# Pairwise field products: the next tile's fields loaded in four pieces behind stores 1 to 4

**Trace summary.** How to read it: one execution, slowest core, us unless ns; L and a number is a source line. 1 busy time by engine, 2 the same in 40 slices (tenths; PEclk the granted TensorE clock), 3 DMA queues, 4 the chain that set the end, 5 groups by cost and what they waited for, 6 DMA issues and landing times.

```text
span 760.0 us, 12323 instructions
## 1 busy us (share of the span) xinstructions
PE 668.9 (88%) x3776; PEld 581.3 (76%) x3776; DVE 645.2 (85%) x815; ACT 248.5 (33%) x416; POOL 174.1 (23%) x147
## 2 busy tenths in 40 slices
PE   5777779979898998989899898989989898998995
PEld 4555668868787887878788787878878787887884
DVE  5999879978798987978899787989879787997996
ACT  7545323313232332323223232323323232332320
POOL 3312122312222231222223122222312222231220
PEclk9767899999999999999999999999999999999998
DMA  5798699999999999999999999999999999999998
GB/s 200 285 367 280 264 337 404 343 418 378 376 419 359 426 338 426 388 383 414 349 426 349 423 387 378 419 356 426 340 422 391 383 420 349 426 347 425 401 416 368
DMA packets 41566, 285.15 MB, mean 375 GB/s; under 512 B 4624, under 2 KB 4752, under 8 KB 39632
## 3 DMA queue, kind: packets, MB, share of 16 engines
q1 hardware_dynamic: 39744, 278.41, 91.3%
q0 software_dynamic: 1808, 6.55, 2.9%
HBM read 24.90 MB, written 260.05 MB: 375 GB/s over the span
## 4 chain that ended last, share of the span: by engine, by line
PE 44%; DVE 26%; DMA 19%; issue 9%; ACT 1%; DVEq 0%; SPq 0%
PE products L349 36%; DVE staging L389 22%; DMA out<-staging 19%; PE flip_bank L326 8%; DVE w_parts L374 4%; ACT w_parts L277 1%; DMA w_raw<-w 0%; DVEq L385 0%; ACT left L268 0%; SPq L213 0%; ACT x_high L263 0%; SPq L202 0%
## 5 line engine op out<-in xcount | busy, mean ns | idle before, releaser
L389 DVE TENSOR_TENSOR staging<-products,x_sb 128x640 f32<-128x640 f32 (+15 forms) x784 | 604.0, 827 | 100.0 <-DMA out<-staging 50.5
L349 PE MATMUL products<-w_parts,left 128*128 128x512 f32 (+7 forms) x2752 | 606.0, 366 | 79.0 <-DVE staging L389 67.6
L349 PEld LDWEIGHTS products<-w_parts,left 128*128 128x128 f32 x2752 | 469.8, 199 | 159.6 <-DVE staging L389 55.3
L268 ACT CAST left<-flip_bank 128x512 fp32r<-128x512 f32 x256 | 150.3, 587 | 490.9 <-PE flip_bank L326 490.8
L235 POOL TENSOR_TENSOR x_low<-x_sb,x_high 128x512 f32<-128x512 f32 x128 | 166.2, 1299 | 513.4 <-ACT x_high L263 513.4
L326 PE MATMUL flip_bank<-ident,x_high 128*128 128x128 f32 x512 | 105.9, 290 | 5.4 <-POOL x_low L235 5.4
L326 PE MATMUL flip_bank<-ident,x_low 128*128 128x128 f32 x512 | 104.0, 287 | 0.0
L263 ACT CAST x_high<-x_sb 128x512 fp32r<-128x512 f32 x128 | 79.7, 623 | 1.3 <-DMA x_sb<-x 1.2
L326 PEld LDWEIGHTS flip_bank<-ident,x_high 128*128 128x128 f32 x512 | 66.6, 147 | 12.3 <-issue 5.4
L326 PEld LDWEIGHTS flip_bank<-ident,x_low 128*128 128x128 f32 x512 | 68.6, 149 | 0.0
L374 DVE TENSOR_TENSOR w_parts<-w_raw,w_parts 64x1024 fp32r<-64x1024 f32 x31 | 41.2, 1328 | 8.3 <-ACT w_parts L277 7.3
## 6 DMA issues: line engine op xcount, KB each, us to landing
out<-staging SPq DMA_DIRECT2D x256, 992.0 KB, 5.2
x_sb<-x SPq DMA_DIRECT2D x15, 1024.0 KB, 8.1
w_raw<-w POOLq DMA_DIRECT2D x12, 512.0 KB, 4.5
w_raw<-w SPq DMA_DIRECT2D x3, 512.0 KB, 6.3
x_sb<-x SPq DMA_DIRECT2D x1, 896.0 KB, 5.5
w_raw<-w POOLq DMA_DIRECT2D x1, 256.0 KB, 4.8
x_sb<-x SPq DMA_DIRECT2D x1, 128.0 KB, 2.4
```

Of the source, the lines that this page charges most:

```text
L268: nc.scalar.copy(left[:, m % LEFTS, :, :], flip_bank[m % 2][:, :, :]).then_inc(left_set, 1)
L349: done = nc.tensor.matmul(products[k % PSLOTS][:, place * E:(place + cut) * E], left[:, i // 2 % LEFTS, 2 * part + i % 2, :], w_parts[:, p ...
L389: done = nc.vector.tensor_tensor(staging[:, at * E:(at + n) * E], products[k % PSLOTS][:, place * E:(place + n) * E], x_sb[buf][:, j * E:( ...
```

**Starting point.**

- median of 3 runs: 760.01 us (759.97 to 760.92)
- profiled execution, its span: 760.0 us
- TensorE matmul busy: 668.9 us (88%)
- VectorE busy: 645.2 us (85%)
- ScalarE busy: 248.5 us (33%)
- GpSimd busy: 174.1 us (23%)
- DMA: 285.15 MB, mean 375 GB/s
- SyncE's and the other hardware queue's packets: 91.3% of 16 DMA engines' time
- chain of waits that ended last: TensorE 44%, VectorE 26%, DMA 19%, issue 9%

**Computes.**

```python
PAIRS = np.array(list(itertools.combinations(range(32), 2)))
xi = x[:, PAIRS[:, 0]]                          # x: (2048, 32, 64) float32
xj = x[:, PAIRS[:, 1]]
out = jnp.einsum('bpe,pfe->bpf', xi, W) * xj    # W: (496, 64, 64), out: (2048, 496, 64)
```

**Patch.** The single load of 1 MB behind store 1 becomes four loads, each of a quarter of the columns (8 fields, 2 KB of each of 128 rows, 256 KB), behind stores 1, 2, 3 and 4. The waits for the fields count four loads a tile.

```diff
+PIECES = 4
...
-                eng.wait_ge(x_in[buf], 16 * (turn if buf == 0 else turn + 1))
+                eng.wait_ge(x_in[buf], 16 * PIECES * (turn if buf == 0 else turn + 1))
...
-                    if c == 1 and not last:
-
-                        sp.dma_start(x_sb[1 - buf][:, :],
-                                     x_rows[bass.ds((t + 1) * P, P), :]).then_inc(x_in[1 - buf], 16)
+                    if 1 <= c <= PIECES and not last:
+
+                        piece = slice((c - 1) * N * E // PIECES, c * N * E // PIECES)
+                        sp.dma_start(x_sb[1 - buf][:, piece],
+                                     x_rows[bass.ds((t + 1) * P, P), piece]).then_inc(x_in[1 - buf], 16)
```

**Outcome.** The edit saved 2.8% of the run time.

The changed kernel takes 739.27 us (median of 4 runs, 737.79 to 740.0) against 760.46 us for the kernel before (759.97 to 761.69) on the same chip: a ratio of 0.972, with a 95% interval of 0.970 to 0.974. That is 21 us faster. The profiled execution spans 736.0 us where that of before spans 760.0 us. One of the later executions of the kernel before took 1530.22 us, twice as long as all others, and is left out of every comparison.

What follows compares the result with a forecast made beforehand. The prediction took DMA as the nearer bound, with 1.3 us idle per tile. It counted 1.0 us saved per tile, 15 us over 15 loads: 760 - 15 = 745 us, with a range of 736 to 761 us.

Steps and rivals of the forecast that it cites:

- DMA is the nearer bound: Steady tile of 44.4 us: DMA busy 43.1 us, TensorE 40.41 us; about 1.3 us of DMA time unused, mostly at its end.
- Store 2 lands some 3 us earlier: Store behind the 1 MB load: takes 9.04 us to release VectorE, should land some 3 us earlier, about when wanted.
- Stores 3 to 5 then land later relative to their wants: Stores after the second, now with load pieces among them: later against their wants, waits of half a microsecond each.
- The three product slots mostly absorb those waits: Product slots in a steady tile: mostly absorb the half-microsecond waits expected for stores 3 to 5.
- that fall of the clock: Behind the stall at 419.5 to 422 us: clock falls to 0.71 in 422 to 425 us.
- The gain is capped by the idle DMA time: Steady tile: compute engines get ahead by nearly 2 us, DMA allows only its idle 1.3 us; 1.0 us counted per tile.
- The load costs as much of the DMA engines' time as before: Load of the next tile's fields: 2 KB rows assumed as costly per byte as 8 KB rows; no bytes added or removed.
- The way to a slower kernel: Each 256 KB piece takes 0.4 us more DMA: 1.6 us per tile against 1.0 saved, 769 us; slower has chance 0.16.

**Why the prediction was right in direction and short in size.**

The main cause: the load was spread over four stores instead of standing as one block between stores 1 and 2. With that spreading and the old 8 KB rows (every fourth partition in each piece) the kernel took 734.7 us, 26 us under the kernel before; with the short rows but all four loads still behind store 1 it took 757.5 us, 3.5 us under it. The change, with both the spreading and the short rows, measured 739.3 us against 760.5. Its gain has two parts: the DMA engines are idle for 0.4 us of a tile in place of 1.3, and busy for 42.45 us in place of 43.2.

The prediction was 745 us, 15 us of gain, in a range of 736 to 761 us; the gain was 21 us. Its steps:

- *DMA is the nearer bound, and each tile leaves about 1.3 us of DMA time unused, at its end.* This held. The queue's share of 97.0% of 44.55 us leaves 1.3 us idle, and after the change the tile runs at 99.1%. By the section "The DMA setup-cost knee" of the page "SBUF — State Buffer" of the Trainium skill, a DMA-bound transfer should be made as large a single transfer as possible. Here the measurement decides against it: with other DMAs queued on both sides, four loads of 256 KB beat one of 1 MB by 21 us.
- *Store 2 lands some 3 us earlier.* This held. It took 6.0 us after against 9.0 before in the two tiles read most closely, 5.9 to 7.0 against 8.9 to 10.4 us over eleven tiles.
- *Stores 3 to 5 then land later relative to their wants, with waits of half a microsecond each.* Half right. Over ten tiles VectorE waited 35 times for a store, 0.8 us on average, in place of 19 times 1.9 us: more and shorter waits, each longer than forecast. But the stores behind land earlier too. In the tile read most closely the two that followed store 2 took 9.9 and 9.3 us from issue to landing before, and 8.0 us each after.
- *The three product slots mostly absorb those waits.* They don't. TensorE still waits 2.95 us a tile for VectorE, against 3.97 before (29.5 and 39.7 us in ten). It saves 1.0 us of idle time and 0.72 us of busy time (40.48 to 39.76 us a tile, from 404.8 and 397.6 us in ten, with the same number of matmuls). The second part fits the clock: the granted clock fell to 0.76 and 0.63 of full speed, towards the lower of its two levels (2.4 and 1.2 GHz), right behind 2.8 us in which TensorE stood still before, and doesn't fall in the ten tiles after. The prediction named that fall of the clock but put no price on it. It cost nothing in the sum, since the sum was capped by DMA.
- *The gain is capped by the idle DMA time: 1.0 us of the 1.3 comes back per tile.* The idle time fell by 0.95 us, so this term was sized right. Why it was idle is shown by leaving out half of the matmuls from the kernel before: the wait for a store still reaches 3.5 us, but the idle time is 0.35 us and the kernel takes 746.0 us. So what a stall costs in idle DMA time here is what the compute engines can't catch up before the tile's end. Whether the stall or the clock's fall behind it weighs more in TensorE's lateness wasn't separated.
- *The load costs as much of the DMA engines' time as before.* This is the step that failed. Busy DMA time fell from 43.2 to 42.45 us a tile for the same bytes: 0.76 us, 11 us over 15 loads, where the sum had nothing. That is more than the 6 us by which the forecast gain fell short, as the whole kernel gained less (21 us) than 15 steady tiles would (26 us). The prediction had only looked at the row length, for what it might add. Row length does matter a little and in that direction: with 8 KB rows on every fourth partition busy time is 42.0 us. In the trace's single packets the most frequent duration is 309 ns for a row of 8 KB and 84 ns for one of 2 KB, 336 ns for four: an estimate of 0.2 us a tile. But the spreading took off more: from 43.2 to 42.0 us with the rows unchanged.
- *The way to a slower kernel: 0.4 us more for each piece through short rows and turns between writing and reading, 1.6 us a tile.* But for the 0.2 us of the short rows nothing of it was seen. Even eight loads of 1 KB rows took 739.9 us, the same ratio to the kernel before as the change.

How the pieces lie over the partitions counts as well. With the same places and row length, 32 neighbouring partitions per piece took 747.3 us and every fourth partition 734.7 us, 1.0 us a tile of busy DMA time apart. The Trainium skill, page "SBUF — State Buffer", section "Door 1: The DMA port swizzle", says that a transfer's rate depends on how many of 16 ports its partitions reach, and that 32 neighbouring ones reach 8; by its formula every fourth partition reaches all 16. The two runs agree with that, and so do the pieces' landing times of 7.7 and 6.2 us.

Where the busy time went can be read from the single packets, as those of loads and stores differ in size. Per tile, as a share of 16 engines:

| load | its packets us | mean of one, ns | packets of stores us |
|---|---|---|---|
| one of 1 MB, 8 KB rows (before) | 3.6 | 449 | 39.5 |
| spread, 2 KB rows (the change) | 3.2 | 100 | 39.1 |
| spread, 32 neighbouring partitions, 8 KB rows | 3.1 | 383 | 39.8 |
| spread, every fourth partition, 8 KB rows | 2.5 | 311 | 39.4 |

In the one block 36% of the load's packets took over 450 ns, where 309 is the most frequent duration; spread over every fourth partition 0.5% did. So 1.1 of the 1.2 us saved by that kernel stand in the load's own packets. In the change 0.4 us come from the load's packets and 0.4 us from those of the stores.

What stays open is what held the load's packets up in the block. The runs show that it takes both, the spreading over the stores and the spreading over the partitions: with only the first, busy time is 43.1 us, with only the second 43.0 us, with both 42.0 to 42.6 us. No run separates the mechanism.

**What to carry to other kernels.**

When a queue near saturation also feeds a ring of buffers, put large prefetches in pieces between the transfers that the ring waits for, and spread each piece over the whole range of partitions, with its rows as long as that allows: 8 KB rows on every fourth partition took 734.7 us, 2 KB rows on every partition 739.3 us. Price a wait by what can't be caught up later, which shows as idle time on the nearest limit, and not by its length. And where DMA is that limit, don't hold its busy time for fixed by the bytes: 17.3 MB a tile took 42.0 to 43.2 us of it here, by order and layout alone.

**What was not expected of the hardware.**

- Loads by themselves ran fast at the kernel's start (442 GB/s in 4 to 6 us, at a full DMA share), yet the 1 MB load between stores brought the rate down to 242 to 288 GB/s in 414 to 418 us of the kernel before. Over the 11 us behind the first load's issue the rates were 341 GB/s for one load, 371 GB/s for the change and 389 GB/s for every fourth partition.
- Behind store 2 SyncE needed 0.9 to 1.3 us for issuing a store or a load that takes it 0.35 us elsewhere. In the changed kernel (start us, us, ...):

```profile
400.58 0.35 SPq L219 DMA_DIRECT2D x_sb<-x  x1
401.53 0.93 SPq L214 DMA_DIRECT2D out<-staging  x1
402.64 1.29 SPq L219 DMA_DIRECT2D x_sb<-x  x1
404.58 0.97 SPq L214 DMA_DIRECT2D out<-staging  x1
405.74 1.23 SPq L219 DMA_DIRECT2D x_sb<-x  x1
```

  It hardly held the kernel up: the DMA share of that stretch was 1.00, and SyncE has 1% of the chain of waits that ended last. With eight loads a tile it had 12%.
- With half of the matmuls TensorE was granted a mean clock of 0.86 and still the kernel with one load took 746.0 us, with the DMA engines idle for only 0.35 us a tile.
